# Graph network, last attention pass: gathers and scatters of GpSimd interleaved one and one

### What is the reference?

```python
x = x + gcn(layernorm_relu(x))            # two graph convolutions
x = x + relational_attention(...)
x = x + rgcn(...)                          # two relational convolutions
h = jnp.maximum(_layernorm(x), 0.0)
# last layer, over edges sorted by dst:
h_src, h_dst = h[src], h[dst]
e = jnp.tanh(jnp.concatenate([h_src, h_dst], -1) @ W_attn.T + b_attn) @ w_out
m = segment_max(e, dst); ex = jnp.exp(e - m[dst])
alpha = ex / segment_sum(ex, dst)[dst]
x = x + segment_sum(alpha[:, None] * h_src, dst)
```

### Which lines change?

From chunk 3 on the eight gathers of chunk i and the eight scatters of chunk i-3 are no longer two blocks but one loop, a gather and a scatter in each turn. Both waits, for `g_used` and for `y_ready`, stand ahead of that loop. The number of transfers, their sizes and their targets are the same; the first three chunks of gathers and the last three of scatters are issued in blocks as before.

```diff
+                    def get_and_put(c, done):
+                        free(pool, g_used, c)
+                        ready(pool, y_ready, done)
+                        for t in range(T):
+                            e = (CH - 1 - c.index) * T + t
+                            gather(pool, g[c.k][:, t, :], sum2b, last_i[:, e:e + 1]).then_inc(gathered[c.k], 16)
+                            e = (CH - 1 - done.index) * T + t
+                            scatter_valid(pool, out, out_i[:, e:e + 1], y[done.k][:, t, :]).then_inc(scattered[done.k], 16)
+
...
-                    for i in range(CH + 3):
-                        if i < CH:
-                            get(at(0, i))
-                        if i >= 3:
-                            put(at(0, i - 3))
+                    for i in range(3):
+                        get(at(0, i))
+                    for i in range(3, CH):
+                        get_and_put(at(0, i), at(0, i - 3))
+                    for i in range(CH, CH + 3):
+                        put(at(0, i - 3))
```

### What does the profiler show before the change?

How to read it: one execution, slowest core, us unless ns; L and a number is a source line. 1 busy time by engine, 2 the same in 40 slices (tenths; PEclk the granted TensorE clock), 3 DMA queues, 4 the chain that set the end, 5 groups by cost and what they waited for, 6 DMA issues and landing times. The chain is left out here.

```text
span 5962.5 us, 83046 instructions
## 1 busy us (share of the span) xinstructions
PE 3576.0 (60%) x20253; PEld 2893.9 (49%) x20253; DVE 4538.0 (76%) x9881; ACT 2129.5 (36%) x5553; POOL 3189.2 (53%) x3170
## 2 busy tenths in 40 slices
PE   6505554543222199996454888885999964444442
PEld 3202222322222199996111777674899963444442
DVE  9868886886788677787775788885676758888886
ACT  0003333443222144442565344443333324444443
POOL 7514446775777555551001444442565537777776
PEclk9856665555555589897565799897777876666655
DMA  2116653333666554441343556653999954443442
GB/s 55 41 38 188 188 175 90 100 103 89 86 98 98 80 96 93 88 93 39 113 139 116 96 111 110 111 111 66 187 208 205 207 154 112 111 108 108 108 108 66
DMA packets 519843, 669.14 MB, mean 112 GB/s; under 512 B 236610, under 2 KB 255521, under 8 KB 519758
## 3 DMA queue, kind: packets, MB, share of 16 engines
q1 hardware_dynamic: 414070, 567.45, 29.0%
q0 software_dynamic: 100992, 99.78, 20.7%
q10 hardware_dynamic: 4696, 1.07, 0.1%
HBM read 375.19 MB, written 296.99 MB: 113 GB/s over the span
## 5 line engine op out<-in xcount | busy, mean ns | idle before, releaser
L810 POOL DMA_INDIRECT ra_g<-x,last_i x392 | 376.2, 960 | 418.8 <-DVEq L2421 308.5
L810 POOL DMA_INDIRECT rb_g<-sum2a,last_i x392 | 399.7, 1020 | 280.4 <-DVEq L2421 153.0
L810 POOL DMA_INDIRECT a_g<-h,last_i x392 | 386.4, 986 | 287.2 <-DVEq L1816 176.7
L1857 PE MATMUL rb_m_ps<-wrel,rb_by_rel 128*128 128x64 f32 x3136 | 456.4, 320 | 42.6 <-DVEq L2441 42.6
L1857 PEld LDWEIGHTS rb_m_ps<-wrel,rb_by_rel 128*128 128x128 f32 x3136 | 452.1, 235 | 47.3 <-DVEq L2441 47.3
L821 POOL DMA_INDIRECT out<-a_y,out_i x392 | 402.2, 1026 | 135.9 <-issue 118.5
L810 POOL DMA_INDIRECT ca_g<-x_info,src_i x392 | 388.5, 991 | 159.7 <-issue 119.3
L810 POOL DMA_INDIRECT cb_g<-sum0a,last_i x392 | 401.4, 1024 | 131.8 <-issue 128.8
L810 POOL DMA_INDIRECT a_g<-sum2b,last_i x392 | 395.5, 1009 | 119.5 <-issue 119.5
L1857 PE MATMUL a_m_ps<-wrel,a_by_rel 128*128 128x64 f32 x3136 | 398.9, 293 | 0.0
L1857 PEld LDWEIGHTS a_m_ps<-wrel,a_by_rel 128*128 128x128 f32 x3136 | 393.4, 209 | 0.0
(11 more groups left out here) (625 smaller groups left out, 10511.2 us busy)
## 6 DMA issues: line engine op xcount, KB each, us to landing
x_info<-nf_x SPq DMA_DIRECT2D x48, 528.0 KB, 2.7
z_nodes<-nf_z SPq DMA_DIRECT2D x49, 512.0 KB, 3.1
rb_nz<-z_nodes SPq DMA_DIRECT2D x49, 512.0 KB, 10.4
nf_x<-in_x SPq DMA_DIRECT2D x48, 512.0 KB, 4.6
rb_nx<-in_x SPq DMA_DIRECT2D x48, 512.0 KB, 6.7
out<-rb_ny SPq DMA_DIRECT2D x48, 512.0 KB, 5.3
state<-a_s SPq DMA_DIRECT2D x49, 264.0 KB, 3.7
sum0a<-ca_s SPq DMA_DIRECT2D x49, 256.0 KB, 2.5
```

The source lines that it names most:

```text
L810: return pool.indirect_dma_start(out=tile, out_offset=None, in_=dram_t, in_offset=bass.IndirectOffsetOnAxis(ap=idx, axis=0))
L1857: last = nc.tensor.matmul(m_ps[:, t * D:(t + 1) * D], by_rel[:, rr, t * P:(t + 1) * P], wrel[:, which, rr, :], start=(rr == 0), stop=(rr = ...
```

### What were the times without the change?

| | |
|---|---|
| time, median of 3 | 5966.05 us (5953.16 to 6002.41) |
| profiled execution, its own time | 5964.16 us |
| profiled execution, span | 5962.5 us |
| VectorE (DVE) busy, share of the span | 4538.0 us, 76% |
| GpSimd (POOL) busy, share of the span | 3189.2 us, 53% |
| gathers `a_g<-sum2b`, 392 | 395.5 us, mean 1009 ns |
| scatters `out<-a_y`, 392 | 402.2 us, mean 1026 ns |

### Did it help?

The kernel now needs 1.2% more time.

The changed kernel is slower by 1.25%: 6047.2 us (median of 4 runs, 6042.79 to 6056.43) against 5969.83 us (4 runs, 5953.16 to 6002.41), a ratio of 1.0125 with a 95% interval of 1.0079 to 1.017.

What follows compares the result with a forecast made beforehand. GpSimd, through VectorE's wait for gathers, was to set the pace. 12 us for the lost lead plus 10 us for switches made 22 us more, giving 5987 us, between 5960 and 6018 in 8 cases of 10.

Steps and rivals of the forecast that it cites:

- the gathers' lead: In the pass, gathers ran ahead of scatters; losing this delays front(48) 12 us, 2 of them estimated landing.
- dearer switches: In the new loop, alternating gathers and scatters costs 0.045 us per extra switch, up to 29 us; a third counted, 10.
- at the old pace: In the new loop, the 736 issues keep 1.3225 us each, so the last gather is written near 5904.
- The other way the time might have gone: GpSimd's loop: alternating spares long issues, turn falls to 20.5 us, time stays at 5966 us; no separate chance given.

### Why was the prediction wrong?

**What was right.** That the change would be slower, and by which path: GpSimd's issues become the pace, and VectorE waits for the landing of gathers that now are the last issue but one of a turn of sixteen. In the changed kernel VectorE waited for gathers 42 times, 95.3 us, between 4960 and 5900 us of the profile, and before not at all. The loss of the gathers' lead was put at 12 us, 2 of them an estimate for the landing that named no row; it measured 11.7, with 2.2 for landing. But the prediction added up 22 us, for the lead and for dearer switches, and the pass lost 85.

**A term that was undersized.** Alternating makes each undisturbed issue dearer: a gather that follows a scatter takes 0.97 us where one behind a gather takes 0.94, a scatter that follows a gather 1.02 where one behind a scatter takes 0.98. The prediction worked out up to 29 us from such switches and counted 10. All turns pay it: eight times 0.07 us, less the 0.09 that a turn of two blocks paid already, is 0.47 us a turn and 22 us in 46 turns.

**The step that failed** is "at the old pace": that the issues which VectorE stretches would stay as they were, 1.018 us in the mean. The 736 issues of the pass, pauses included, took 73.4 us more. Of these 22 are the dearer switches and 4 are longer pauses; the other 48, the main part of the 85 us that the pass lost, are stretched issues. This is the main cause: an issue of GpSimd that begins while VectorE is running a large operation with both operands in SBUF does not end until about 0.85 us after that operation. Over all traces of this case that distance was 0.80 to 0.91 us for the three operations that stretch most, whenever the issue began over 0.05 us behind the operation's start and over 0.25 us of the operation were left, 818 issues, gathers and scatters alike. They are VectorE's subtraction of the mean (128x1024, 1.22 us), its addition of the gathered rows (as large) and its last addition for `y` (128x512, 0.69 us). Where VectorE added an operand from PSUM, 128x1024 and 1.22 us long as well, 268 issues that began as far inside took 0.94 to 1.02 us, undisturbed. Of the issues that began less than 0.05 us behind the start of one of the three, 1 of 52 was stretched.

The dearest place is the subtraction of the mean: in the changed kernel it made one issue of each turn 1.8 to 1.9 us long, in 41 turns of the 41 seen between 4950 and 5890 us, against 4 in the same stretch of the kernel before, where in the 41 other turns an issue began 0.00 or 0.01 us after it and took 0.94 to 1.02. Against undisturbed issues, those that began within it lost 42 us over the pass where they had lost 6, those within the addition of the gathered rows 21 where 9, those within the addition for `y` 21 where 17.

**What shows it.** A memset of 0.27 us on VectorE ahead of that subtraction moved it so that a gather began 0.17 us ahead of it; the long issue went, GpSimd's turn of eight pairs fell from 8 x (1.177 + 1.048) + 4.9 = 22.7 us to 8 x (0.998 + 1.080) + 5.1 = 21.7, and the kernel, with more work, took 1.0071 times the time of the kernel before (1.0048 to 1.0093) and not 1.0125. The same memset behind the subtraction left the issue at 1.88 us and the ratio at 1.0166 (1.0127 to 1.0204). Moving two small operations that follow the subtraction changed nothing (1.014).

The Trainium skill, page "SBUF — State Buffer", section "Who interferes with whom", has it that a VectorE instruction with two SBUF inputs contends with a GpSimd instruction that reads SBUF, and that the order of issue decides which is held up. The trace agrees for the issue that comes second: 0.19 us behind the start of the subtraction it took 1.88 us, and 0.97 when it began 0.17 us ahead; the lists of row numbers that these transfers take do lie in SBUF. It does not agree for the other order: with the issue 0.17 us ahead VectorE was not held up, and the subtraction took its usual 1.22 us.

**Why it comes back every turn.** In the changed kernel VectorE starts each chunk at the landing of a certain gather, so its subtraction falls at a fixed distance from GpSimd's issues: one began 0.18 to 0.20 us behind its start in 40 turns of 41, and what collides once collides each time. Eight and eight with the scatters first, which loses the lead without alternating, took 1.0079 times the time before, with a scatter of 1.8 to 2.0 us in 43 turns of 43. VectorE's wait is not needed for it, though. With the alternation kept and the gathers one chunk further ahead, an issue began 0.17 to 0.22 us behind the subtraction in each of nine turns from 4944 to 5112 us, and VectorE waited for no transfer until 5122.

In the kernel before the two engines were in step as well, at another distance. Four issues at this place began 0.28, 0.27, 0.15 and 0.09 us behind the subtraction and were stretched, the last at 5020.70 us; in all 41 turns after that up to 5890 one began 0.00 or 0.01 us behind it and was not, and VectorE's turns took 20.9 to 21.1 us in 39 of 40. So the pace from which the prediction started was that of a harmless distance, and the orders differ in the distance. What brings the engines to one distance and keeps them there, and that the lead gave the kernel before the turns to slide to a harmless one, is argued from this, not shown.

**The other way the time might have gone,** that alternating would spare the long issues and leave the time at 5966 us, did not come: long issues did depend on the order, but the other way.

**What falls of a later reading,** that keeping the gathers' lead would save the time. A kept lead does not save the alternation: with gathers one chunk further ahead the ratio was 1.0109, GpSimd's turn was 22.4 us before VectorE had waited once, and VectorE then waited for scatters (63.7 us) in place of gathers. With both waits ahead but blocks of eight, gathers first, the ratio was 1.0083. So the terms do not add up run by run: in each of these runs GpSimd's turn came out above the 20.95 us that VectorE's took in the kernel before, and it ended with VectorE waiting and the collision in every turn.

### What carries over to other kernels?

In every order that was run here, two engines at nearly one pace fell into step, at a distance that repeated itself turn after turn; where it was a bad one, a collision came in every turn and cost more than the slack (12 us) that had been given up. Before reordering GpSimd's indirect transfers, look in the timeline at which VectorE operations their starts fall into, and reckon with one issue in each turn being held until the longest operation with both operands in SBUF is over: here 0.9 us a turn. A long issue whose end keeps its distance to the end of another engine's operation, and not to its own start, points to a collision and not to work.

### What did the runs show that I had not expected?

- An indirect issue of 0.97 us became 1.88 us through a VectorE operation that had begun 0.19 us earlier, and stayed at 0.97 when it began 0.17 us ahead of that operation.
- Adding 0.27 us of idle work per chunk to VectorE took the ratio from 1.0125 to 1.0071; the same work a few instructions later took it to 1.0166.
- Undisturbed, a gather that follows a scatter cost 0.03 us more than one that follows a gather, and a scatter that follows a gather 0.04 us more than one that follows a scatter.
